# A bound on the gather of item rows, with an index above it for empty entries

### What does this kernel compute?

```python
h = item_feat @ W_item.T + b_item
b = user_feat @ W_user.T + b_user
x = layernorm(x + relu(adj @ h + b))                 # layer 1; x is 10000 x 128
d = sum(adj, axis=1) ** -0.5
x = layernorm(x + relu((d * adj * d.T) @ x @ W))     # layer 2
# adj: 10000 x 10000 float32, an entry is there with chance 0.0002, and the whole diagonal is there
```

### What was edited?

The gather of `item` rows gets a bound of N - 1, and an index above it is left out and is no error. The index is now written as `code - 1`, where `code` is 0 in an empty place, so that the place holds the bits of -1, which as an unsigned number lies above the bound. A row that isn't fetched leaves in `G` what stood there before; the four buffers `G` are set to zero at the start, by GpSimd, ahead of the constants. The gather of values and all of layer 2 stay as they were.

```diff
-        NZERO = 11 + RING
+        NZERO = 11 + 2 * RING
...
             for b in range(RING):
                 pool.memset(tile_base[b][:, :], b * P * N).then_inc(s_zero, 1)
+                pool.memset(G[b][:, :, :], 0.0).then_inc(s_zero, 1)
...
                     for q in range(CH):
                         pool.indirect_dma_start(G[pp][:, q, :], None, item,
-                                                bass.IndirectOffsetOnAxis(ap=jix[pp][:, q:q + 1], axis=0)
-                                                ).then_inc(s_G[pp], 16)
+                                                bass.IndirectOffsetOnAxis(ap=jix[pp][:, q:q + 1], axis=0),
+                                                bounds_check=N - 1, oob_is_err=False).then_inc(s_G[pp], 16)
...
                 dve.wait_ge(s_G[pp], 16 * CH * kk)
-                link(nc.vector.tensor_copy(jix[pp][:, :], col[:, :]))
+                link(nc.vector.tensor_scalar(jix[pp][:, :].bitcast(I32), code[:, :], -1.0, None, ALU.add))
```

### What did one profiled run look like?

The page is one execution under the profiler, slowest core; times in us unless marked ns, Lnnn a source line. Parts: engine busy times, 40 slices in busy tenths (PEclk is TensorE's granted clock), DMA queues, the critical chain, the costliest instruction groups (busy, mean ns, idle before and its releaser), DMA issues.

```text
span 1433.6 us, 22319 instructions
## 1 busy us (share of the span) xinstructions
PE 1068.5 (75%) x5297; PEld 699.3 (49%) x5297; DVE 1085.2 (76%) x5980; ACT 865.6 (60%) x1268; POOL 670.7 (47%) x914
## 2 busy tenths in 40 slices
PE   0278888877888888778887878888787865676664
PEld 0135545454554554444554545545454555566554
DVE  0188888888888887888888788888886665777775
ACT  0597776777767676777777777777776511222221
POOL 0044444534444444444434353443434337888784
PEclk9987887897878787887888788788887565766776
DMA  9999999999999999999999999999997113333342
GB/s 349 265 409 407 408 409 409 408 411 410 410 404 404 398 387 399 370 399 379 382 395 400 366 406 402 398 399 392 395 394 252 25 25 82 95 94 94 97 97 61
DMA packets 124115, 454.65 MB, mean 317 GB/s; under 512 B 34450, under 2 KB 74852, under 8 KB 83988
## 3 DMA queue, kind: packets, MB, share of 16 engines
q1 hardware_dynamic: 59300, 410.46, 71.3%
q0 software_dynamic: 20864, 27.36, 7.7%
q10 hardware_dynamic: 43824, 15.42, 4.3%
HBM read 442.92 MB, written 10.24 MB: 316 GB/s over the span
## 4 chain that ended last, share of the span: by engine, by line
DMA 57%; POOL 11%; issue 11%; PE 9%; ACT 4%; ACTq 4%; DVE 3%; POOLq 0%; SPq 0%; DVEq 0%
DMA adj_rows<-in_adj_dram 57%; POOL G L449 8%; ACT signs L662 4%; ACTq L670 3%; PE bank L496 3%; PE bank L570 2%; PE bank L531 1%; PE bank L534 1%; POOL Gs L445 1%; POOL vix L443 1%; PE bank L520 1%; DMA G<-y_scratch,jix 1%; POOL vraw L418 0%; POOL G L422 0%; DMA G<-in_L_gnn_item_feat_dram,jix 0%
## 5 line engine op out<-in xcount | busy, mean ns | idle before, releaser
L662 ACT ACTIVATE signs<-adj_rows 128x2500 bf16<-128x2500 f32 (+1 forms) x316 | 720.7, 2281 | 133.2 <-DMA adj_rows<-in_adj_dram 128.8
L496 PE MATMUL bank<-signs,pow 128*128 128x500 bf16 (+1 forms) x1580 | 470.5, 437 | 244.0 <-ACT signs L662 200.0
L496 PEld LDWEIGHTS bank<-signs,pow 128*128 128x128 bf16 (+1 forms) x1580 | 145.2, 107 | 482.6 <-ACT signs L662 215.8
L412 POOL TENSOR_TENSOR vix<-rel,tile_base 128x3 uint32<-128x3 uint32 x79 | 15.0, 190 | 534.0 <-DVE rel L923 518.2
L418 POOL DMA_INDIRECT vraw<-in_adj_dram,vix x237 | 224.9, 949 | 74.0 <-issue 73.9
L422 POOL DMA_INDIRECT G<-in_L_gnn_item_feat_dram,jix x237 | 223.9, 945 | 72.2 <-issue 72.2
L570 PE MATMUL bank<-M,G 128*128 128x128 f32 x474 | 120.8, 382 | 84.1 <-DMA G<-y_scratch,jix 40.8
L449 POOL DMA_INDIRECT G<-y_scratch,jix x158 | 152.0, 962 | 40.0 <-issue 31.0
L570 PEld LDWEIGHTS bank<-M,G 128*128 128x128 f32 x474 | 96.9, 274 | 99.5 <-issue 57.4
L531 PE MATMUL bank<-M,G 128*128 128x128 f32 x632 | 117.9, 349 | 1.6 <-DMA G<-in_L_gnn_item_feat_dram,jix 1.6
L531 PEld LDWEIGHTS bank<-M,G 128*128 128x128 f32 x632 | 113.6, 268 | 1.8 <-issue 1.8
(11 more groups left out here) (144 smaller groups left out, 1931.8 us busy)
## 6 DMA issues: line engine op xcount, KB each, us to landing
adj_rows<-in_adj_dram SPq DMA_DIRECT2D x312, 1250.0 KB, 24.8
G<-in_L_gnn_item_feat_dram ACTq DMA_DIRECT2D x78, 64.0 KB, 7.6
y_scratch<-y ACTq DMA_DIRECT2D x78, 64.0 KB
G<-y_scratch SPq DMA_DIRECT2D x78, 64.0 KB
out_dram<-y ACTq DMA_DIRECT2D x78, 64.0 KB
vraw<-in_adj_dram,vix POOLq DMA_INDIRECT x237, 5.8
G<-in_L_gnn_item_feat_dram,jix POOLq DMA_INDIRECT x237, 6.1
G<-y_scratch,jix POOLq DMA_INDIRECT x158, 2.6
```

Of the source, the lines that this page charges most:

```text
L496: last = nc.tensor.matmul(psM[pp][:, 0:CW], pow2[0:n, blk, :], signs[p][0:n, j * CW:(j + 1) * CW], start=(blk == 0), stop=(blk == NB - 1))
L662: nc.scalar.activation(signs[p][0:n, :], adj_rows[b][0:n, p * PW:(p + 1) * PW], ACT.Sign, accum_out=sgn[b][0:n, p:p + 1]).then_inc(s_sign[ ...
```

### What were the times without the change?

| what | before |
|---|---|
| median of the runs | 1437.76 us |
| the profiled execution's own time | 1435.29 us |
| its span in the trace | 1433.6 us |
| TensorE / VectorE / ScalarE / GpSimd busy | 1068.5 / 1085.2 / 865.6 / 670.7 us |
| chain that ended last, DMA share | 57%, all of it `adj_rows<-in_adj_dram` |
| bytes moved | 454.65 MB, 442.92 MB of them read from HBM |
| queue q1 (`adj`) | 410.46 MB, 71.3% of the 16 engines' span |
| queue q0 (all indirect gathers) | 27.36 MB, 7.7% |

### Faster or slower?

The edit saved 1.0% of the run time.

| kernel | median us | runs | ratio to before, 95% interval |
|---|---|---|---|
| before | 1436.93 | 4 (1435.04 to 1438.18) | |
| changed | 1421.59 | 4 (1418.54 to 1425.17) | 0.9895 [0.9868, 0.9922] |

The change saves 15.3 us, about 1.1%, and the interval lies clear of 1. The profiled execution took 1422.6 us (span 1421.0), against 1435.29 (1433.6) before.

A forecast was written before the change was run, and what follows sets the result against it. The prediction took the stream of `adj` through the full DMA engines in layer 1 as the bound. Its terms summed as 1437.8 - 12 + 1 = 1427 us, range 1417 to 1439, with layer 2 as before.

The forecast's parts named there:

- Time that other queues take from the DMA engines is time of the kernel: Layer 1: the `adj` stream keeps the DMA engines 0.99 to 1.02 busy, so engine time of other queues counts fully.
- I take 12 us: Layer 1 gather queue: gain from not fetching empty rows, a third of row fetches, taken between 9 and 18 us.
- 1 us: Kernel start: four 128x512 clears on GpSimd, some 2 us, of which 1 us was taken on the path.
- The strongest way to be slower: Layer 1, GpSimd: software row handling makes bounded gathers some 4 us, not 0.95; about 1700 us; chance of slower 0.13.
- The way to no change: Layer 1 gather queue: a left-out row still costs a descriptor, as long in the engine as before; chance of same 0.17.

### Why the prediction came out right, and which of its terms were off

**The main cause.** Layer 1 is bound by the DMA engines, which stream 400 MB of `adj` and are 98 to 102% busy at 390 to 408 GB/s, before and after. The change stops some 10,280 rows (5.22 MB) from being moved by the same engines. The gather queue's engine time fell from 110 to 91 us, while the stream of `adj` kept its 1022 to 1023 us, and the kernel went from 1436.9 to 1421.6 us. That the rows are the cause was shown from both sides. With the bound and the clears kept but every row fetched, the gain was gone: 1438.0 us against 1435.6 of the kernel before on that chip, ratio 1.0022 [1.0003, 1.0041]. With the third gather of each tile simply not issued, 10,100 rows less without any bound, it was there: 1416.2 us, ratio 0.9869 [0.9851, 0.9887]. With all 30,336 rows left out it grew to 35.3 us (1400.3 us).

**"Time that other queues take from the DMA engines is time of the kernel": right, with a discount.** In layer 1, from 100 to 1040 us, the gather queue gave up 14.1 us of the engines (4.9% to 3.4%). At that price all 10,280 rows are 17 us, over the whole kernel the queue gave up 19, and the kernel got 15.3, or 18 with the bound's own cost put aside. With all rows left out, the queue's time fell from 110 to 63 us (4.5% of 1398.9), 47 us, and the kernel gained 35 to 38: three quarters to four fifths. Why the rest is lost isn't shown.

**The term "I take 12 us" for the rows: right mechanism, too small.** The prediction had bounds of 9 us (a value costs as much as a row) and 18 us (values free), and took a value nearer to the first. The kernel with all rows left out shows which end holds: its queue of values and empty requests takes 10 us of engine time in 940 us, against 46 us (4.9%) before. Values are nearly free, and the term was about 18 us, the upper bound: 17 to 19 us by engine time, and 18 by the ratios 0.9895 and, with every row fetched, 1.0022. The estimate by bytes, 13 us at 400 GB/s or 1.3 ns a row, was low for the same rows, because a copy of row 0 took 1.7 ns of the engines and another row 1.2 ns.

**The term "1 us" for the added work: not contradicted, but for a reason that did not hold.** It was meant for the four clears of 128x512. They took 0.51 us each, 2.0 us in all, but ScalarE's first signs began at 51.2 us against 51.3 before, since what ScalarE waits for there is its own load of the diagonal, which held its queue from 2.7 to 49.9 us before and from 4.6 to 49.8 after: nothing was lost at the start. What does cost is the bounded kernel as a whole, about 3 us by the ratio 1.0022 (0.4 to 6 by its interval). Its place isn't shown. The gather grew from 945 to 1005 ns, 14 us over 237 of them on GpSimd, which is 48% busy and hidden in layer 1; that this is the place is only a guess.

**The strongest way to be slower, bounded gathers of 4 us each: did not happen.** From one bounded gather to the next it is 1.31 us, against 1.25 us before. The Trainium skill, in "Perfetto Trace Analysis", section "GPSIMD Engine Instruction", says to time GpSimd by the spacing of the starts and not by the reported span; here both show the same 0.06 us. The timeline of GpSimd in the changed kernel (start, duration, line, [idle before]):

```profile
502.10 1.02 POOL L423 DMA_INDIRECT G<-in_L_gnn_item_feat_dram,jix  x1 [0.30 <-issue]
503.42 1.00 POOL L423 DMA_INDIRECT G<-in_L_gnn_item_feat_dram,jix  x1 [0.30 <-issue]
504.73 1.00 POOL L423 DMA_INDIRECT G<-in_L_gnn_item_feat_dram,jix  x1 [0.30 <-issue]
```

**The way to no change, a left-out row that costs the engines as much as before: did not happen either.** It had a left-out row take the engines as long as a fetched one. Left-out rows and values together took some 0.2 ns of the engines each, against 1.7 ns for the copy of row 0 that it replaces. Leaving 10,100 requests out altogether (ratio 0.9869) brought 0.0026 more than leaving out the rows (0.9895), about the 0.0022 that the bound costs.

**The sum.** By the middle values 12 and 1 were both too small, and their errors partly cancel: 18 - 3 = 15 us, forecast 11, measured 15.3. That the sum came this near is in part luck; that the kernel gets faster by the engine time of the rows is not.

**What stays open.** Where the bound's 3 us are lost, and why the kernel with all rows left out gets back only three quarters or a little more of the engine time. A difference in the hand-over from layer 1 to layer 2 can't be put down to the rows left out: from the last signs to the first gather of layer 2 the profiled execution of before took 48.7 us and that of the changed kernel 44.7, but with the bound alone it was 45.9 and with different rows in the empty places 44.4, and both of these move every row. The 48.7 were seen in one profiled execution, and how often they occur wasn't measured.

### What carries over to other kernels?

Where a stretch keeps the DMA engines full, price a side queue by its engine time in that stretch, split over its kinds of requests: here the 4-byte requests were almost free and the 512-byte rows carried the time. An out-of-range index that isn't fetched was then a cheap way to drop padding from an indirect gather, worth here nearly as much as not asking at all; its buffers have to hold harmless numbers beforehand. Point padding nowhere rather than at one common row.

### What did the runs show of the hardware that had not been expected?

- A copy of row 0 took 1.7 ns of the 16 engines, another row of the same table 1.2 ns. With the copies replaced by 384 different rows the queue's share from 100 to 1040 us fell from 4.9 to 4.4% at equal bytes, and the kernel's time by 2.2 us with an interval that touches 1 (ratio 0.9984 [0.9967, 1.0001]).
- A left-out row still moves 4 bytes (15.41 MB less for 30,336 rows), and the packets don't show it: a gather of 128 places has 32 packets whether its rows are fetched or left out (20864 in both), and leaving rows out only makes some of them smaller.
- The page's line of bytes read from HBM doesn't follow the rows that are left out: it is 442.92 MB before, after, and with all rows left out. The queue's own bytes (27.36, 22.14 and 11.95 MB) are the ones that fell. Of the kernels here only the one that doesn't issue the third gather has a lower figure on the HBM line, 437.74 MB.
